# An early-fusion transformer block on one core: the router's stage taken apart and its work put into attention and the first shared expert tiles

## The chip, the core and the metric

The kernel runs on one core of a Trainium2 chip. Its engines are TensorE (PE in the rows; PEld is its loading of weights), VectorE (DVE), ScalarE (ACT), GpSimd (POOL) and SyncE (SP), which here only issues transfers. Each runs its own list of instructions and waits for the others by semaphores. The metric is the time of one execution on the device in microseconds (us); less is better.

## The reference

32 images are cut into 36 patches each and embedded; behind them stand 128 text rows per batch, so that a batch has 164 rows of 256. Attention with 16 heads and a causal mask follows, and then a mixture of experts on 5248 rows: two shared experts see every row, and each row goes to the two of eight routed experts with the largest scores.

```python
h = concatenate([tok(x), txt], axis=1)               # 32 x (36 + 128) x 256
h = h + attn(layernorm(h))
u = layernorm(h)
xn = rmsnorm(u)                                       # times g_shared or g_routed
mlp = lambda x, W1, b1, W2, b2: gelu(x @ W1 + b1) @ W2 + b2    # 256 -> 1024 -> 256
h_s = sum over the 2 shared experts of mlp(xn)
scores = sigmoid(u @ centroids)                       # 8 per row
gpk, i_topk = top_k(scores, 2); gk = gpk / scores.sum()
h_r = sum over the 2 chosen of gk * mlp_chosen(xn)
return h + u + h_s + h_r
```

## The kernel before, in words

Four stages follow each other, each a block that all engines enter and leave together. `front` embeds the patches and splits attention's weights. All large products run as three 16-bit products: an operand is split into a high half (by ScalarE, `W.high` for weights) and a low half (by VectorE, `W.low`), and high x high, high x low and low x high are summed.

`attention` has 64 steps, two groups of eight heads per batch, in a software pipeline of all engines: TensorE multiplies and transposes, ScalarE makes exponents and high halves, VectorE maxima, shifts, low halves, the division and the residual (`residual`, lines 757 and 758), POOL the masked keys `kbd`. The first 8 steps are written out, the rest is a hardware loop of four steps. SyncE stores each batch's rows of the result to DRAM (`h2`) and loads the shared experts' weights.

`router` loads the 41 blocks of 128 rows again, turns the experts' first biases, finds the largest shared weight (`W.largest`, `find_largest`, `find_scales`) and splits these weights, takes the rows' mean and variance (`bn_stats`, then a chain with two powers on POOL), and then runs over the blocks: VectorE writes the normalised block `r_xn` (line 1058) and the layer norm `r_h` (line 1061), TensorE turns it (line 950) and multiplies it by the eight centroids (line 958), POOL adds the shared second biases (line 935), SyncE stores both to DRAM. When all scores are there, the top two, the counts per expert (TensorE, line 976), each row's two slots and gates are worked out on whole tables of 41 x 8 values per partition.

`experts` runs 21 shared tiles of 256 rows (15 `EARLY` ones, 6 late) and 48 routed tiles between them. A shared tile has two units, one per shared expert; a unit is 48 up-projection matmuls (lines 1476 to 1478, `f_ps`) and 48 down-projection matmuls of the unit before (lines 1488 to 1490, `f_y`), and between them at every second unit the four transposes of the next tile (line 1464, `f_t`). ScalarE and VectorE split the turned tile (`split`: `f_xh`, line 1555, and `f_xl`, line 1604) and the hidden values (`f_hf`, line 1563; `f_hh`, line 1611; `f_hl`, line 1613), and VectorE finishes a tile (`finish_early`, line 1619). In the first eight tiles (`SPLIT`) VectorE also looks for the largest weight of the routed experts (`largest`, line 1194, two per unit), which SyncE loads; in the following ones ScalarE and VectorE split these weights (lines 1262 and 1270). From the start of `experts` POOL fetches the 41 blocks of `xn` and sends each row to its two slots in DRAM by indirect transfers (line 1732, 82 of them), from where the routed tiles load. At the end POOL gathers the routed results.

## Time and profile before

| | before |
|---|---|
| time, median of 3 runs | 1858.17 us (1858.1 to 1859.62) |
| the profiled execution | 1857.55 us |
| its span | 1855.8 us |
| busy share of the span: PE, DVE, ACT, POOL | 90%, 72%, 45%, 39% |
| mean granted TensorE clock | 0.944 |
| bytes moved | 163.30 MB, 88 GB/s |

The span is the time from the first to the last recorded instruction. A busy time is the time in which an engine had an instruction in work; matmuls are pipelined, and their ends are modelled, so that the start of one and the start of the next tell more than the length shown. The granted clock is the share of TensorE's full speed: 1.00 is the level of 2.4 GHz and 0.50 that of 1.2 GHz.

### The profile page before, as it was taken

To read this page: it belongs to the slowest core of one execution; us is meant where nothing else is said; L and a number is where in the kernel's file an instruction comes from. 1 tells how busy PE (TensorE), PEld (TensorE's weight loads), DVE (VectorE), ACT (ScalarE), POOL (GpSimd) and SP (SyncE) were. 2 spreads that over 40 slices of the span, in tenths; PEclk is the share of its full clock that TensorE was granted. 3 is DMA by queue.
4 is the path that set the end of the run, shared out by engine and by line. 5 is a ranking of instruction groups with operands and counts; after the bars stand their busy time and mean duration, and the time that the engine had idled before them with its cause. 6 is when DMAs were issued, how large, how long until landed. Compare 5 with 4: busy or idle time off the path is not lost.

```text
span 1855.8 us, 47100 instructions
## 1 busy us (share of the span) xinstructions
PE 1667.8 (90%) x16180; PEld 1385.7 (75%) x16181; DVE 1333.3 (72%) x2671; ACT 831.9 (45%) x1659; POOL 719.5 (39%) x656
## 2 busy tenths in 40 slices
PE   3379999999999996093999999999999999999996
PEld 3357767676676764083888888899989989989885
DVE  2468998989899895696776787665556555655685
ACT  2135555555555552342433575544344434443442
POOL 2187676767767673361762320000000000000476
PEclk9789999999999997555999999999999999999998
DMA  7140001000010001353675563311111111111465
GB/s 209 33 144 30 26 25 45 25 28 25 28 42 25 28 25 36 125 199 106 230 250 181 167 221 124 113 47 51 45 51 46 51 45 50 46 51 45 137 199 168
DMA packets 122250, 163.30 MB, mean 88 GB/s; under 512 B 12104, under 2 KB 108184, under 8 KB 121784
## 3 DMA queue, kind: packets, MB, share of 16 engines
q1 hardware_dynamic: 111640, 135.17, 22.5%
q0 software_dynamic: 9840, 26.88, 4.5%
q10 hardware_dynamic: 720, 0.60, 0.1%
q8 instruction: 30, 0.49, 0.1%
q14 instruction: 20, 0.16, 0.0%
HBM read 99.02 MB, written 63.58 MB: 88 GB/s over the span
## 4 chain that ended last, share of the span: by engine, by line
PE 47%; DVE 2%; DMA 2%; issue 1%; POOL 1%; ACT 0%; POOLq 0%; DVEq 0%; ACTq 0%
PE f_ps L1476 8%; PE f_ps L1478 8%; PE f_ps L1477 8%; PE f_y L1490 8%; PE f_y L1489 8%; PE f_y L1488 8%; PE f_t L1464 2%; DMA f_arena<-y_rows,slot 1%; POOL f_arena L1757 1%; DMA out_dram<-f_arena 0%; DVE f_hl L1613 0%; DVE f_arena L1653 0%; DVE w1r L1270 0%; DVE f_hh L1611 0%; DVE w2r L1270 0%
## 5 line engine op out<-in xcount | busy, mean ns | idle before, releaser
L636 POOL TENSOR_TENSOR kbd<-qk,head_of 128x1312 f16<-128x1312 f16 x130 | 305.8, 2372 | 121.6 <-DVE qk L695 121.6
L1757 POOL DMA_INDIRECT f_arena<-y_rows,slot x82 | 87.5, 1067 | 668.8 <-DMA y_rows<-f_out 639.8
L1563 ACT ACTIVATE f_hf<-f_ps,b1T_r,scale_r 128x256 f32<-128x256 f32 x384 | 196.0, 560 | 303.6 <-PE f_ps L1478 303.6
L1563 ACT ACTIVATE f_hf<-f_ps,b1T_s,scale_s 128x256 f32<-128x256 f32 (+1 forms) x336 | 169.4, 556 | 224.6 <-PE f_ps L1478 194.3
L1476 PE MATMUL f_ps<-f_xh,w1r 128*128 128x256 f16 x768 | 209.3, 273 | 1.2 <-issue 1.2
L1478 PE MATMUL f_ps<-f_xh,w1r 128*128 128x256 f16 x768 | 209.3, 273 | 0.0
L1488 PE MATMUL f_y<-w2r,f_hh 128*128 x768 | 209.3, 273 | 0.0
L1477 PE MATMUL f_ps<-f_xl,w1r 128*128 128x256 f16 x768 | 209.3, 273 | 0.0
L1490 PE MATMUL f_y<-w2r,f_hl 128*128 x768 | 209.3, 273 | 0.0
L1489 PE MATMUL f_y<-w2r,f_hh 128*128 x768 | 209.3, 273 | 0.0
L1488 PE MATMUL f_y<-w2s,f_hh 128*128 128x256 f16 x656 | 179.5, 274 | 4.8 <-DVE f_out L1634 4.8
L1476 PE MATMUL f_ps<-f_xh,w1s 128*128 128x256 f16 (+1 forms) x672 | 180.9, 271 | 2.2 <-DVE f_xl L1604 2.2
L1478 PE MATMUL f_ps<-f_xh,w1s 128*128 128x256 f16 (+1 forms) x672 | 180.8, 271 | 0.0
L1477 PE MATMUL f_ps<-f_xl,w1s 128*128 128x256 f16 (+1 forms) x672 | 180.8, 271 | 0.0
L1489 PE MATMUL f_y<-w2s,f_hh 128*128 128x256 f16 x656 | 179.5, 274 | 0.0
L1490 PE MATMUL f_y<-w2s,f_hl 128*128 128x256 f16 x656 | 179.5, 274 | 0.0
L1626 DVE SCALAR_TENSOR_TENSOR f_out<-f_y,scale_r,f_arena 128x256 f32<-128x256 f32 x96 | 42.0, 479 | 171.4 <-PE f_y L1490 167.7
L1613 DVE SCALAR_TENSOR_TENSOR f_hl<-f_hf,scale_r,f_hh 128x512 f16<-128x512 f32 x192 | 144.2, 751 | 6.9
L1613 DVE SCALAR_TENSOR_TENSOR f_hl<-f_hf,scale_s,f_hh 128x512 f16<-128x512 f32 (+1 forms) x168 | 124.1, 739 | 6.0
L1611 DVE TENSOR_SCALAR f_hh<-f_hf,scale_r 128x512 f16<-128x512 f32 x192 | 93.4, 486 | 43.3 <-ACT f_hf L1563 39.8
L578 ACT ACTIVATE eT_tt<-at_turn 128x512 f16<-128x512 f32 x128 | 69.5, 594 | 100.6 <-PE at_turn L470 96.2
L1611 DVE TENSOR_SCALAR f_hh<-f_hf,scale_s 128x512 f16<-128x512 f32 (+1 forms) x168 | 81.0, 482 | 44.2 <-ACT f_hf L1563 41.8
(305 smaller groups left out, 3996.1 us busy)
## 6 DMA issues: line engine op xcount, KB each, us to landing
f_arena<-in_L_ffn_W_r_dram SPq DMA_DIRECT2D x64, 512.0 KB, 5.1
slot_rows<-attn_zeros SPq DMA_DIRECT2D x16, 784.0 KB, 3.3
f_rows<-slot_rows SPq DMA_DIRECT2D x48, 256.0 KB, 2.7
y_rows<-f_out SPq DMA_DIRECT2D x48, 256.0 KB
f_rows<-xn_rows SPq DMA_DIRECT2D x21, 256.0 KB, 5.2
xn_rows<-r_xn SPq DMA_DIRECT2D x41, 128.0 KB, 1.7
base_rows<-r_h SPq DMA_DIRECT2D x41, 128.0 KB, 1.7
f_sent<-xn_rows POOLq DMA_DIRECT2D x41, 128.0 KB, 4.3
```

Of the source, the lines that this page charges most:

```text
L578: act.activation(to, src, ACT.Copy, scale=E_SCALE).then_inc(S["t_hi"], 1)
L636: last = g.tensor_tensor(kbd[q][:, part], qk[q][:, 1, part].unsqueeze(1).to_broadcast([P, HG, SEQ]), head_of[:].unsqueeze(2).to_broadcast( ...
L1476: pe.matmul(o, w1_at(HI, k, col), xh[:, k, 0:cols], start=k == 0, stop=False)
L1477: pe.matmul(o, w1_at(HI, k, col), xl[:, k, 0:cols], start=False, stop=False)
L1478: mm = pe.matmul(o, w1_at(LO, k, col), xh[:, k, 0:cols], start=False, stop=k == KD - 1)
L1488: pe.matmul(o, hh[q][:, j, col], w2_at(HI, j), start=first and j == 0 and b == 0, stop=False)
L1489: pe.matmul(o, hh[q][:, j, col], w2_at(LO, j), start=False, stop=False)
L1490: mm = pe.matmul(o, hl[q][:, j, col], w2_at(HI, j), start=False, stop=last and j == HJ - 1 and b == count - 1)
L1563: last = act.activation(hf[p % 2][:, j2, 0:cols], pair[p][:, j2, 0:cols], ACT.Gelu, bias=bias_of(2 * p + j2), scale=scale[:, 1:2])
L1611: dve.tensor_scalar(hh[q][:, o, 0:cols], hf[p % 2][:, :, 0:cols], scale[:, 2:3], None, ALU.mult).then_inc(S["staged"], 1)
L1613: dve.scalar_tensor_tensor(hl[q][:, o, 0:cols], hf[p % 2][:, :, 0:cols], scale[:, 2:3], hh[q][:, o, 0:cols], ALU.mult, ALU.subtract).then_ ...
L1757: g.indirect_dma_start(y[q][:, b], None, T["y"][:, :], bass.IndirectOffsetOnAxis(ap=T["slot"][:, which, t:t + 1], axis=0), bounds_check=NT ...
```

## The change

There is no `router` any more. Its parts go to three places.

*Memory.* The 128 KB per partition that will hold the routed experts' weights (`wr`) serve as an arena until those arrive: attention's buffers lie in it, and `Held`, which keeps the 41 blocks of result rows (`V.h2`), their statistics and the norm's vectors. The text rows of batch t are block t and stay where attention wrote them; the 36 patch rows of each batch still go through DRAM (`h2_patch`) and come back as blocks 32 to 40. The normalised rows `xn` lie at the arena's end. The biases are turned in `front`.

*Attention.* SyncE loads the shared weights twice, in raw parts. VectorE does `W.largest` in steps 0 to 7, `find_largest` and `find_scales` in steps 8 and 10, `W.low` in steps 12 to 19, and `bn_stats` of one block (`statistics`) in every batch; ScalarE does `W.high` in steps 11 to 18. Twenty steps instead of eight are written out. At the tail the norm's chain runs for blocks 0 to 7.

*The first eight shared tiles* (units m = 0 to 15, written out). TensorE gets a `point(k)` after the up-projection and one after the down-projection of each unit, for k to 21: the logits of one pair of blocks (4 passes) and the 4 transposes of the next pair. VectorE normalises four blocks per unit (`normed`) in units 0 to 9, takes the patch rows' statistics, and does the top two in units 12 and 13 (`chosen`), the starts in 14 and the gates in 15. ScalarE copies the turned pairs and writes the layer norm (`unbased`), POOL adds the biases (`based`), works out the slots (`slots`) behind unit 14 and then sends all rows straight from `xn`. ScalarE's splits of the last three routed experts' weights, which overwrite `xn`, wait for these sends (`sent_split`).

```diff
+    T["h_text"] = T["held"].h2
...
-            for i in range(2):
+            for i in range(UNROLLED):
...
+                    if live and of_step(s, HIGH_AT):
+                        W.high(act, *of_step(s, HIGH_AT))
...
+                g.wait_ge(S["eps_done"], 1)
+                g.tensor_tensor(V.a[:, c], V.a[:, c], V.minus_half[:, c], ALU.pow).then_inc(S["root_done"], 1)
+                g.wait_ge(S["eps_done"], 2)
+                g.tensor_tensor(V.r[:, c], V.ms[:, c], V.minus_half[:, c], ALU.pow).then_inc(S["root_done"], 1)
...
+                def statistics(b):
+                    dve.wait_ge(S["h2_ready"], b + 1)
+                    dve.bn_stats(row(V.stats, b), row(h_text, b))
...
-                        dve.wait_ge(h2_stored[par], 32 * old)
-                    dve.scalar_tensor_tensor(h2[par][:], turn[1][:, 0:D], back[:, 1:2], hb[par][:], ALU.mult, ALU.add)
+                        dve.wait_ge(h2_stored[par], 16 * old)
+                    dve.scalar_tensor_tensor(row(h_text, b), turn[1][:, 0:D], back[:, 1:2], hb[par][:], ALU.mult, ALU.add)
...
+                    if g == 1 and reached(b, 2):
+                        statistics(b - 2)
+                    if live and of_step(s, 0):
+                        W.largest(dve, *of_step(s, 0))
+                    if live and isinstance(s, int) and s == FIND_AT:
+                        W.find_largest(dve)
+                    if live and isinstance(s, int) and s == SCALE_AT:
+                        W.find_scales(dve)
+                    if live and of_step(s, LOW_AT):
+                        W.low(dve, *of_step(s, LOW_AT))
...
+                    if not live and u == 2:
+                        dve.wait_ge(S["root_done"], 2)
+                        norm_factors(dve, V, GROUP_A, link)
+                        statistics(BATCH - 1)
...
+                def store(b):
+                    sp.wait_ge(S["h2_ready"], b + 1)
+                    sp.dma_start(by_batch[b], h2_p[b % 2][:]).then_inc(h2_stored[b % 2], 16)
+                for b in range(BATCH):
+                    if b % 2 == 0:
+                        sp.dma_start(T["xg"][b // 2 * ZROWS:(b // 2 + 1) * ZROWS, :].rearrange("r d -> (r d)").rearrange("(p q) -> p q", p=P), zeros[:]).then_inc(S["zeroed"], 16)
+                    store(b)
+                    if b == 0:
+                        W.load(sp, 0, True)
+                    if b in (4, 5):
+                        W.load(sp, 1, True, range(2 * (b - 4), 2 * (b - 4) + 2))
...
+                def logits(k):
+                    pe.wait_ge(S["xT_ready"], k + 1)
+                    for n, t in enumerate(blocks_of(k)):
+                        for c in range(KD):
+                            mm = pe.matmul(l_ps[:, t * EXPERTS:(t + 1) * EXPERTS], xT[:, KD * n + c, :], V.cent[:, c, :], start=c == 0, stop=c == KD - 1)
+                    mm.then_inc(S["logits_done"], 1)
+
+                def point(k):
+                    if 1 <= k <= PAIRS:
+                        logits(k - 1)
+                    if k < PAIRS:
+                        pe.wait_ge(S["xn_ready"], k + 1)
+                        for n, t in enumerate(blocks_of(k)):
+                            for c in range(KD):
+                                mm = pe.transpose(p_ps[:, (KD * n + c) * P:(KD * n + c + 1) * P], xn[:, t, c * P:(c + 1) * P], T["ident"][:])
+                        mm.then_inc(S["pair_turned"], 1)
+
+                def count():
+                    pe.wait_ge(S["sel_ready"], 1)
+                    chosen = sel.rearrange("p t e -> p (t e)")
+                    pe.matmul(p_ps[:, 0:TT * EXPERTS], preceding, chosen, start=True, stop=True)
+                    pe.matmul(p_ps[:, TT * EXPERTS:(TT + 1) * EXPERTS], ones, sel_sum, start=True, stop=True)
+                    pe.matmul(l_ps[:, 0:TT * EXPERTS], ones, chosen, start=True, stop=True).then_inc(S["counted"], 1)
 
...
+                    if routing and n:
+                        point(2 * n - 1)
+                    if routing and n == COUNT_UNIT:
+                        count()
...
+                    if routing:
+                        point(2 * n)
...
+                def pair_copied(k):
+                    if 0 <= k < PAIRS:
+                        n = KD * len(blocks_of(k))
+                        act.wait_ge(S["pair_turned"], k + 1)
+                        act.activation(xT[:, 0:n, :].rearrange("p k c -> p (k c)"), p_ps[:, 0:n * P], ACT.Copy).then_inc(S["xT_ready"], 1)
+
+                def unbased(k):
+                    if k < PAIRS:
+                        act.wait_ge(S["xn_ready"], k + 1)
+                        for t in blocks_of(k):
+                            last = act.activation(V.h2[:, t, :], V.h2[:, t, :], ACT.Identity, bias=V.nma[:, t:t + 1], scale=V.opa[:, t:t + 1])
+                        last.then_inc(S["unbased"], 1)
...
+                def routing(t):
+                    def parts(u):
+                        m = SHARED * t + u
+                        pair_copied(2 * m - 1)
+                        for k in (2 * m, 2 * m + 1):
+                            unbased(k)
+                        if m == SCORE_UNIT:
+                            act.wait_ge(S["scaled"], 1)
+                            act.activation(score, rest, ACT.Sigmoid).then_inc(S["scored"], 1)
+                        if m == COUNT_UNIT:
+                            act.wait_ge(S["counted"], 1)
+                            act.activation(pos.rearrange("p t e -> p (t e)"), p_ps[:, 0:TT * EXPERTS], ACT.Copy)
+                            act.activation(cnt.rearrange("p t e -> p (t e)"), l_ps[:, 0:TT * EXPERTS], ACT.Copy).then_inc(S["counts_out"], 1)
+                        pair_copied(2 * m)
...
+                    def sent_split(u):
+                        if u == 0:
+                            act.wait_ge(scattered[q], 32 * (SENT[q][1] - SENT[q][0]))
+                        high(t - SPLIT + 1)(u)
+                    shared_tile(t, SHARED * t, sent_split)
...
+                def finish_direct(t):
+                    dve.wait_ge(S["y_done"], t + 1)
+                    dve.wait_ge(S["base_ready"], t + 1)
+                    if t:
+                        dve.wait_ge(S["stored"], 16 * t)
+                    dve.scalar_tensor_tensor(done[:], y_ps[:], T["scale_s"][:, 4:5], V.h2[:, BLK * t:BLK * (t + 1)], ALU.mult, ALU.add).then_inc(S["y_ready"], 1)
...
+                def normed(k):
+                    if k < PAIRS:
+                        for t in blocks_of(k):
+                            last = dve.tensor_scalar(xn[:, t, :], V.h2[:, t, :], V.mean[:, t:t + 1], V.ar[:, t:t + 1], ALU.subtract, ALU.mult)
+                        last.then_inc(S["xn_ready"], 1)
...
+                def chosen(n):
+                    if n == 0:
+                        dve.wait_ge(S["consts"], 1)
+                        dve.wait_ge(S["scored"], 1)
+                    left = (score, rest)[n]
+                    link(dve.tensor_reduce(most, left, AX, ALU.max))
+                    link(dve.tensor_tensor(pick, left, wide(most), ALU.is_equal))
+                    link(dve.tensor_tensor(pick, pick, order.unsqueeze(1).to_broadcast([P, TT, EXPERTS]), ALU.mult))
+                    link(dve.tensor_reduce(most, pick, AX, ALU.max))
+                    link(dve.tensor_tensor(one[n], pick, wide(most), ALU.is_equal))
...
+                def routing(t):
+                    def parts(u):
+                        m = SHARED * t + u
+                        if m == 0:
+                            dve.wait_ge(S["root_done"], 1)
+                            norm_mean_square(dve, V, GROUP_B, link, S["eps_done"])
+                        if m == 1:
+                            dve.wait_ge(S["root_done"], 2)
+                            norm_factors(dve, V, GROUP_B, link)
+                        for k in (2 * m + 2, 2 * m + 3):
+                            normed(k)
+                        if m == 2:
+                            patch_statistics(range(BATCH, BATCH + 5))
+                        if m == 3:
+                            patch_statistics(range(BATCH + 5, TT))
+                            norm_variance(dve, V, GROUP_C, link, S["eps_done"])
+                        if m == 4:
+                            dve.wait_ge(S["root_done"], 3)
+                            norm_mean_square(dve, V, GROUP_C, link, S["eps_done"])
+                        if m == 5:
+                            dve.wait_ge(S["root_done"], 4)
+                            norm_factors(dve, V, GROUP_C, link)
+                        if m == SCORE_UNIT:
+                            dve.wait_ge(S["logits_done"], PAIRS)
+                            dve.tensor_tensor(rest, l_ps[:, 0:TT * EXPERTS].rearrange("p (t e) -> p t e", e=EXPERTS),
+                                              V.inv_r.unsqueeze(2).to_broadcast([P, TT, EXPERTS]), ALU.mult).then_inc(S["scaled"], 1)
+                        if m in (SCORE_UNIT + 1, SCORE_UNIT + 2):
+                            chosen(m - SCORE_UNIT - 1)
+                        if m == COUNT_UNIT:
+                            starts()
+                        if m == COUNT_UNIT + 1:
+                            gates()
+                        largest(t)(u)
...
+                def based(k):
+                    g.wait_ge(S["unbased"], k + 1)
+                    n = len(blocks_of(k))
+                    own = V.h2[:, 2 * k:2 * k + n]
+                    g.tensor_tensor(own, own, V.b2s[:, 0:1, :].to_broadcast([P, n, D]), ALU.add).then_inc(S["base_ready"], 1)
...
+                for k in range(8, PAIRS):
+                    based(k)
+                slots()
+                R.reduce(g)
+                for q, (lo, hi) in enumerate(SENT):
+                    for t in range(lo, hi):
+                        for which in range(2):
+                            g.indirect_dma_start(T["xg"][:, :], bass.IndirectOffsetOnAxis(ap=T["slot"][:, which, t:t + 1], axis=0),
...
-        router(nc, A, T, w1s, w2s)
-        w1r, w2r = sb("w1r", [P, EXPERTS, 2, KD, HID], F16), sb("w2r", [P, EXPERTS, 2, HJ, D], F16)
-        experts(nc, A, T, w1s, w2s, w1r, w2r, out)
+        experts(nc, A, T, w1s, w2s, wr, out)
```

The first place is TensorE in the second unit of the first tile; `f_t` is the turned next tile, `f_pairs` the turned pair, `f_logits` the scores, and `wr` the arena. Before:

```order
L1476 MATMUL f_ps<-f_xh,w1s 128x256
L1477 MATMUL f_ps<-f_xl,w1s 128x256
L1478 MATMUL f_ps<-f_xh,w1s 128x256
L1464 MATMUL f_t<-ident,f_rows 128x128 x4
L1488 MATMUL f_y<-w2s,f_hh 128x256
L1489 MATMUL f_y<-w2s,f_hh 128x256
L1490 MATMUL f_y<-w2s,f_hl 128x256
```

and in the changed kernel:

```order
L1392 MATMUL f_ps<-f_xh,w1s 128x256
L1393 MATMUL f_ps<-f_xl,w1s 128x256
L1394 MATMUL f_ps<-f_xh,w1s 128x256
L1363 MATMUL f_logits<-wr 128x8 x4
L1373 MATMUL f_pairs<-ident,wr 128x128 x4
L1356 MATMUL f_t<-ident,wr 128x128 x4
L1404 MATMUL f_y<-w2s,f_hh 128x256
L1405 MATMUL f_y<-w2s,f_hh 128x256
L1406 MATMUL f_y<-w2s,f_hl 128x256
```

The four passes and four transposes of a point stand between the up-projection and the next tile's transposes; another point follows the down-projection.

The second place is VectorE between two steps of attention, in the written-out part: the division of one step (`at_v`), and the shift of the scores by their maximum (`at_scores`), which opens the next. Before:

```order
L742 RECIPROCAL inv<-at_v 128x8
L742 RECIPROCAL inv_p<-at_v 36x8
L746 TENSOR_TENSOR attn_o<-at_v,inv 128x128
L746 TENSOR_TENSOR attn_o_p<-at_v,inv_p 36x128
L732 REGISTER_ALU
L733 TENSOR_TENSOR e_tt<-at_scores,top 128x1024
L734 TENSOR_TENSOR e_p<-at_scores_p,top 128x16x36
```

and in the changed kernel, with the arena as `wr`:

```order
L863 RECIPROCAL wr<-at_v 128x8
L863 RECIPROCAL wr<-at_v 36x8
L867 TENSOR_TENSOR wr<-at_v,wr 128x128
L867 TENSOR_TENSOR wr<-at_v,wr 36x128
L877 BN_STATS wr<-wr 128x6
L1097 SCALAR_TENSOR_TENSOR w2s<-wr,scale_s,w2s 128x1024
L854 TENSOR_TENSOR wr<-at_scores,wr 128x1024
L855 TENSOR_TENSOR wr<-at_scores_p,wr 128x16x36
```

The row statistics and the low half of a part of the shared weights now stand between the division and the shift.

The third place is VectorE in a unit of the first eight tiles: hidden halves, a tile's finish (`f_out`) and the maxima of routed weights (`top_r`). Before:

```order
L1611 TENSOR_SCALAR f_hh<-f_hf,scale_s 128x512
L1613 SCALAR_TENSOR_TENSOR f_hl<-f_hf,scale_s,f_hh 128x512
L1619 SCALAR_TENSOR_TENSOR f_out<-f_y,scale_s,f_out 128x512
L1194 TENSOR_REDUCE top_r<-f_arena 128x1 x2
L1611 TENSOR_SCALAR f_hh<-f_hf,scale_s 128x512
L1613 SCALAR_TENSOR_TENSOR f_hl<-f_hf,scale_s,f_hh 128x512
```

and in the changed kernel, in unit 12:

```order
L1576 TENSOR_SCALAR f_hh<-f_hf,scale_s 128x512
L1578 SCALAR_TENSOR_TENSOR f_hl<-f_hf,scale_s,f_hh 128x512
L1586 SCALAR_TENSOR_TENSOR f_out<-f_y,scale_s,wr 128x512
L1680 TENSOR_REDUCE wr<-wr 128x41
L1681 TENSOR_TENSOR wr<-wr 128x328
L1682 TENSOR_TENSOR wr<-wr 128x328
L1683 TENSOR_REDUCE wr<-wr 128x41
L1684 TENSOR_TENSOR wr<-wr 128x328
L1686 SCALAR_TENSOR_TENSOR wr<-wr 128x328
L1036 TENSOR_REDUCE top_r<-f_arena 128x1 x2
L1576 TENSOR_SCALAR f_hh<-f_hf,scale_s 128x512
L1578 SCALAR_TENSOR_TENSOR f_hl<-f_hf,scale_s,f_hh 128x512
```

Six operations on the score tables now stand between the tile's finish and the maxima, ahead of the next unit's hidden halves.

## Rows read from the trace of the kernel before

**Rows 1.** Windows by stage: us, busy (instructions) by engine, PEclk, DMA share, GB/s.

```profile
93.50:735.60 642.10, 612.52 (x6864) 437.14 (x6864) 554.62 (x1283) 332.69 (x707) 450.92 (x366) 0.97 0.10 37
735.60:871.35 135.75, 53.75 (x257) 50.67 (x257) 102.01 (x228) 46.07 (x102) 50.94 (x55) 0.50 0.40 129
871.35:1191.50 320.15, 318.14 (x2892) 284.38 (x2892) 239.66 (x348) 163.57 (x288) 112.13 (x122) 0.99 0.57 190
```

**Rows 2.** Timeline at the seam: start us, us, engine, line, operation, tile [idle before <-releaser].

```profile
735.12 0.47 DVE L758 SCALAR_TENSOR_TENSOR h_p<-at_turn,attn_back,hb_p 36x256 f32<-36x256 f32 x1
738.22 0.34 SPq L890 DMA_DIRECT2D b_rows_s<-in_L_ffn_b_s_dram  x1
...
868.82 1.11 PE L1464 MATMUL f_t<-ident,f_rows 128*128 128x128 f32 x4 [17.27 <-DMA f_rows<-xn_rows]
869.97 0.60 ACT L1555 ACTIVATE f_xh<-f_t 128x512 f16<-128x512 f32 x1 [27.42 <-PE f_t L1464]
871.35 0.40 PE L1476 MATMUL f_ps<-f_xh,w1s 128*128 128x256 f16 x1 [1.42 <-DVE f_xl L1604]
```

**Rows 3.** Windows, one batch of attention.

```profile
442.61:461.87 19.26, 18.87 (x216) 13.46 (x215) 17.31 (x41) 10.35 (x22) 13.64 (x12) 1.00 0.03 9
```

**Rows 4.** Timeline of one batch, three engines; last, VectorE's waits from 200 to 600.

```profile
444.11 0.75 DVE L734 TENSOR_TENSOR e_p<-at_scores_p,top 128x576 f32<-128x576 f32 x1
...
445.01 0.53 PE L437 MATMUL at_scores_p<-kbd,qk 128*128 128x288 f16 x3
...
452.74 0.44 ACT L585 ACTIVATE xT<-at_x 128x328 f16<-128x328 f32 x1 [4.50 <-PE at_x L445]
...
459.79 0.77 PE L437 MATMUL at_v<-v_t,eT_tt 128*128 128x17 f16 x24 [0.17 <-DVE eT_pp L696]
...
DVE inv L742 <- PE at_v L437: 17.5, 42, 0.6
```

**Rows 5.** Groups of VectorE instructions (count, busy, mean ns); then two timeline rows.

```profile
L1194 DVE TENSOR_REDUCE top_r<-f_arena 128x1024 f32 x24 | 28.0, 1207 | 0.0
...
L1270 DVE SCALAR_TENSOR_TENSOR w1r<-f_arena,gains_r,w1r 128x1024 f32 x10 | 12.4, 1277 | 0.0
...
60.42 5.33 DVE L207 BATCH_NORM_STATS2 ln_stats<-h_text 128x6 f32<-128x256 f32 x16
...
750.97 0.16 DVE L1210 TENSOR_REDUCE pair_s<-top_s 128x2 f32<-128x4 f32 x1
```

**Rows 6.** A turned tile in the chain of waits; TensorE's timeline in the router.

```profile
905.32 0.44 PE f_t L1464 x4
...
787.38 0.67 PE L950 MATMUL r_ps<-ident,r_xn 128*128 128x128 f32 x2
787.84 0.86 PE L958 MATMUL r_ps<-r_cent,r_xT 128*128 128x8 f32 x4
788.55 0.67 PE L950 MATMUL r_ps<-ident,r_xn 128*128 128x128 f32 x2
```

**Rows 7.** Groups of VectorE instructions, by form.

```profile
L1613 DVE SCALAR_TENSOR_TENSOR f_hl<-f_hf,scale_s,f_hh 128x512 f16<-128x512 f32 x160 | 120.2, 751 | 5.7
L1611 DVE TENSOR_SCALAR f_hh<-f_hf,scale_s 128x512 f16<-128x512 f32 x160 | 78.0, 487 | 43.9 <-ACT f_hf L1563 41.8
...
L1083 DVE TENSOR_TENSOR r_pick<-r_rest,r_most 128x328 f32<-128x328 f32 x1 | 0.5, 500 | 0.0
```

**Rows 8.** Timeline of VectorE and of POOL in the router.

```profile
800.84 0.40 DVE L1061 TENSOR_SCALAR r_h<-r_h,r_opa,r_nma  x1
...
801.49 0.81 DVE L1061 TENSOR_SCALAR r_h<-r_h,r_opa,r_nma  x1
...
801.42 0.73 POOL L935 TENSOR_TENSOR r_h<-r_h,r_b2s 128x256 f32 x1 [1.91 <-DVE r_h L1061]
```

**Rows 9.** Timeline of POOL in the shared tiles.

```profile
906.60 1.01 POOL L1732 DMA_INDIRECT slot_rows<-f_sent,slot  x1 [0.30 <-issue]
907.91 0.98 POOL L1732 DMA_INDIRECT slot_rows<-f_sent,slot  x1 [0.30 <-issue]
```

More of the change, by code:

```diff
@@ L42, with __init__, take @@
 STAT = D + 2
+PB = P // BATCH
+PATCH_BLOCKS = NPATCH // PB
+EXPERTS, SHARED, TOP = 8, 2, 2
+HID = 1024
+HJ = HID // P
+TILE = 256
+BLK = TILE // P
+NT = (TOP * TOKENS + EXPERTS * (TILE - 1)) // TILE
+GROUPS = -(-TOKENS // TILE)
+RMS_EPS = 1.1920929e-07
+X_SCALE = 1024.0
+GROUP_A = slice(0, 8)
+GROUP_B = slice(8, BATCH)
+GROUP_C = slice(BATCH, TT)
+class Arena:
+    def __init__(self, wr, first):
+        self.flat, self.at = wr[:].rearrange("p e w c -> p (e w c)"), 2 * first
+    def take(self, shape, dtype=F32):
+        count = 1
+        for c in shape[1:]:
+            count *= c
+        wide = 2 if dtype in (F32, I32) else 1
+        own = self.flat[0:shape[0], self.at:self.at + count * wide]
+        self.at += -(-count * wide // 16) * 16
+        own = own if dtype == F16 else own.bitcast(dtype)
+        if len(shape) == 2:
+            return own
+        names = "abcd"[0:len(shape) - 1]
+        return own.rearrange(f"p ({' '.join(names)}) -> p {' '.join(names)}", **dict(zip(names, shape[1:])))
@@ L1165, in of, with load @@
         return tensor[e] if isinstance(e, int) else tensor[bass.ds(e, 1)].rearrange("a b c -> (a b) c")
-    def load(self, sp, e, second):
-        for part in range(self.PARTS):
-            before = self.count if second else 0
+    def load(self, sp, e, second, parts=range(PARTS)):
+        for part in parts:
             if second:
```

729 lines of the change are left out of this document (333 added, 396 removed).

## The prediction

> **What bounds the kernel now.** I first cut the span into stages and read each one's busy times [rows 1]. TensorE is busy 612.5 of attention's 642.1 us and 318.1 of 320.2 us in the 15 early shared tiles, but only 53.8 of the 135.75 us of the router, at a granted clock of 0.50. So the seam between the last attention step and the first expert matmul is the one place where the engine that does the work idles.
>
> The timeline at the seam gives its ends [rows 2]: the last residual on VectorE ends at 735.12+0.47 = 735.59, the next stage's first loads go out at 738.22 (they wait until the last rows have landed), the first tile is turned at 868.82, and the first up-projection starts at 871.35. From residual to matmul: 135.76 us.
>
> Attention needs more care, since TensorE looks full there. One batch takes 19.26 us, with VectorE busy 17.31 [rows 3]. The dependence is read from neighbours in the timeline [rows 4]: VectorE's shifted patch exponents end at 444.11+0.75 = 444.86, and the patch scores that need them start on TensorE at 445.01; in the batch's other half TensorE waits 0.17 us at 459.79 for VectorE's `eT_pp`. VectorE in turn idles 19.26−17.31 = 1.95 us of a batch; its longest wait there, for TensorE's `at_v`, is 17.5 us in 42 waits, two in each of 21 batches, 0.42 each. I read those waits as round trips: TensorE can start the work waited for only after VectorE's earlier output. An instruction put between two VectorE steps shifts the whole round.
>
> In the shared tiles a unit (half a tile: one shared expert) takes 320.15/30 = 10.67 us, and TensorE idles 2 us in all 30. Anything added to TensorE there adds its own length, anything on other engines only once they fall behind.
>
> **The change part by part.** The sum is made against the profiled execution, 1857.55 us (span 1855.8, 1.75 outside it); the median is 0.6 higher.
>
> *The seam* loses loads, maxima, splits, statistics, 41 turned blocks and slots. What stays after the last residual: norm factors and one row of statistics on VectorE, which end before the store of the patch rows lands (2.63 us, 735.59 to 738.22 [rows 2]). Then two normalising passes of 0.40 [rows 8], four transposes 1.11, ScalarE's high half 0.60 and VectorE's low half, which ends at 871.35, 0.78 after the high half [rows 2]; with some 0.3 of hand-over, 2.63+0.8+1.11+0.60+0.78+0.3 = 6.2. Term: 6.2−135.76 = **−129.5**. If VectorE's second pair and variance lie in the way it is 5 us less, if nothing waits for the store 2 more: −131 to −124.
>
> *Attention* gets new VectorE work, which by the reading above passes through in full: 8 maxima of 1.2 us [rows 5], some under the first steps' slack, 7; some 17 tiny operations of 0.16, 2.5; 8 low halves at 1.28 plus about 0.5 each in conflict with POOL, 14; 30 row statistics, 5.33/16 = 0.33 each, with its wait 0.38, 11.5. Term: **+35**. ScalarE's eight high halves cost nothing: ScalarE idles 4.50 us in a row in each batch ahead of `xT` [rows 4], and by the low half's 1.28 I estimate a high half at no more. Without that cover they would add 8×1.28 = 10. If VectorE's 1.95 us of idle per batch took most of it, +14 would be left; with every low half doubled and the code of 20 written-out steps late at times, +50. I take the sum because of the 0.15 and 0.17 us between VectorE's outputs and TensorE's use of them [rows 4].
>
> *TensorE in the first eight tiles* gets 82 transposes and 164 logit passes. Four transposes take 0.44 at full clock [rows 6]: 82×0.11 = 9.0. At half clock two transposes and four passes repeat every 1.17 us (788.55 to 789.72), and two transposes take 0.46 of that (787.38 to 787.84), so a pass is 0.71/4 = 0.178; the passes' own row gives 0.86/4 = 0.215. At full clock half of the latter, 0.107: 17.5. The three count matmuls, 1.5. Term: **+28**. Bounds: passes at a quarter of a transpose's columns, 0.067 each, 20; passes that are no faster at full clock (0.178), 38.
>
> *New waits in tiles 6 to 9.* VectorE needs per unit four pairs of 0.751+0.487 = 4.95, a split or finish of the same form 0.75 [rows 7] and two maxima 2.4 [rows 5]: 8.1. With normalising passes it has 9.6 against TensorE's 10.67 plus 1.7 of inserted passes, and keeps up. In the units of the top-2 six or seven operations of 0.50 [rows 7] come on top: 11.1 to 11.6 against 10.67, so it falls behind by 0.5 to 1 in each of four, and the counts go from TensorE over ScalarE to VectorE and POOL within one unit. Behind each late piece the next down matmuls queue. Term: **+8**, by 2 (queues of two units take it up) and 20 (each of six units loses a round trip of 3).
>
> *The scatter* moves from the start of the shared tiles behind the slots. Two sends stand 1.31 us apart [rows 9]: 82×1.31 = 107. The slots are ready some 7.5 us after the eighth tile, so it ends 115 us after it; the weight split that overwrites the last sent rows starts six tiles later, 6×21.3+7 = 135. Nothing waits, with 20 us to spare: 0. SP's stores and weight loads lie beside; the DMA share in these tiles was 0.57 [rows 1], and the fetches of sent rows and reloads of tiles are gone.
>
> Sum: 1857.55−129.5+35+28+8 = 1799.05; with the 0.6 of the median, **1799**.
>
> **A rule against it.** In the router a normalising pass of 0.40 us took 0.81 when POOL's add ran beside it (801.49 with 801.42 [rows 8]); both ended within 0.15 us of each other. The change puts such adds of POOL beside VectorE's most loaded stretch. The Trainium skill, "SBUF — State Buffer", section "SBUF: two separate sides", says that VectorE and GpSimd share a port pair as an exclusive lock, the second to start being blocked whole, for VectorE's two-port modes and for two SBUF inputs against a GpSimd operation that reads SBUF. By that rule, the pair above agreeing, every pass could wait out a POOL add, and the time would be that of the first rival.
>
> **The rivals.**
> 1. VectorE bounds the first eight tiles. POOL has 21 adds of two blocks (2×0.73 [rows 8], 30 us) and some 20 slot operations (14). If VectorE waits out all 44, it has 10×9.6+6×11.5+44 = 209 us against TensorE's 16×10.67+28 = 199; bunched in single units that is +14 more than forecast: 1813, and 1843 if no unit has slack. For it: the 0.81 row. Against: with 9.6 of 12.4 us busy VectorE can lose 2.8 in each of the first ten units before TensorE notices, and POOL's adds there are two of 1.46 per unit.
> 2. Attention's additions vanish in VectorE's idle: 1.95×32 = 62 us idle against 35 added. 1799−35 = 1764. For it: the size. Against: the 0.15 and 0.17 us.
> 3. The seam does not close: the first tile waits for something else that lasts, such as the patch rows' reload, the last weight halves, or the norm's chain over POOL at attention's tail. With 30 to 60 us of it: 1829 to 1859, the upper end being "no change".
> 4. Slower: the scatter outlasts its cover. If a send takes longer in a row of 82 than in a pair, 7.5+82x exceeds 135 from x = 1.55, and the gain of 59 is gone from x = 2.28; at 2.4 us the last split is 69 late: 1868. For it: before, a fetch lay between the pairs, so the trace has no long row of sends. Against: 1.31 within a pair, and a send's own 1.01.
>
> **How the numbers follow.** Main case 0.62, its own range 1783 to 1816 (bounds of the terms, not all at one end); rival 1 0.17, rival 2 0.10, rival 3 0.07 (0.02 of it within 0.2%, 0.01 above), rival 4 0.04 (all slower). A change under 0.2%, 3.7 us, is about what a measurement of this kernel cannot tell from none. Faster 0.93, same 0.02, slower 0.05. For 8 in 10 the range takes the main case and most of rivals 1 and 2's near ends: 1771 to 1829.
>
> **What would show it.** The seam: first `f_ps` matmul some 6 us after the last residual, no stretch at clock 0.50 but a short start. Attention: the first 10 batches longer by some 24 us together, the later ones 19.6 instead of 19.26; if they stay at 19.26, rival 2. First eight tiles: 171 us become about 207, with TensorE's waits some 10 in sum; waits for `f_hl` or `f_xl` spread over all units mean rival 1. Sends 1.3 us apart and no ScalarE wait before the last three splits; otherwise rival 4. From the ninth tile's middle to the end, the time should be as before: 1191.5−871.35−171 = 149 us of early tiles and the same routed part. I would be wrong by most if attention's loop has slack that its tight neighbours hide, or if VectorE's order stalls TensorE in every unit.

## The result and the profile after

| | before | after |
|---|---|---|
| time, median | 1858.23 us (4 runs) | 1809.45 us (4 runs, 1806.32 to 1814.76) |
| ratio, 95% interval | | 0.9741 [0.9729, 0.9754] |
| profiled execution, its span | 1857.55, 1855.8 us | 1814.76, 1813.0 us |
| mean granted clock | 0.944 | 0.966 |

The kernel became 48.8 us faster by the medians; 59 were forecast. The profiled execution happens to be the slowest of the four, so its span fell by 42.8 only. The stages of that execution (attention, the seam, the early shared tiles), in the windows that answer to [rows 1] (us, busy time of PE, PEld, DVE, ACT and POOL, granted clock, DMA share, GB/s):

```profile
95.28:787.35 692.07, 626.75 (x6864) 444.33 (x6864) 589.43 (x1360) 343.06 (x715) 462.51 (x370) 0.95 0.10 36
787.35:793.71 6.36, 1.12 (x5) 0.73 (x5) 4.14 (x16) 1.36 (x2) 1.24 (x2) 0.50 0.35 118
793.71:1150.80 357.09, 349.00 (x3143) 312.46 (x3144) 283.87 (x448) 198.24 (x355) 145.34 (x138) 0.99 0.47 156
```

The router's 135.75 us are 6.36 now. But attention became some 50 us longer and the early tiles 37, at equal numbers of attention matmuls. The timeline at the seam answers to [rows 2]:

```profile
786.88 0.47 DVE L893 SCALAR_TENSOR_TENSOR wr<-at_turn,attn_back,wr 36x256 f32<-36x256 f32 x1
789.94 1.82 DVE L1664 TENSOR_SCALAR wr<-wr 128x256 f32<-128x256 f32 x4 [1.99 <-PEq L542]
791.17 1.12 PE L1356 MATMUL f_t<-ident,wr 128*128 128x128 f32 x4 [4.74 <-DVE wr L1664]
792.33 0.60 ACT L1477 ACTIVATE f_xh<-f_t 128x512 f16<-128x512 f32 x1 [9.60 <-PE f_t L1356]
793.71 0.39 PE L1392 MATMUL f_ps<-f_xh,w1s 128*128 128x256 f16 x1 [1.42 <-DVE f_xl L1569]
```

The residual ends at 787.35, VectorE begins the next stage at 789.94 (2.6 us later, as before), and the steps behind are those that the prediction added up. One of its signs did not show: the granted clock is at 0.50 not for a short start only, but through the whole seam and 5.7 us into the first tile.

Where attention's time went is read batch by batch, from the start of one text residual (line 757 before, 892 after) to the next. The last residual ended at 735.59 before and at 787.35 after, 51.8 us later:

| piece of attention | before | after | more | forecast term |
|---|---|---|---|---|
| start of the span to attention's first POOL operation | 93.49 | 95.28 | 1.8 | 0 |
| to the first residual, and batches 1 to 3 (the maxima) | 107.7 | 119.9 | 12.2 | 7 |
| batch 4 (small operations, reduction over partitions) | 19.4 | 31.4 | 12.0 | 2.5 |
| batches 5 to 8 (low halves) | 76.7 | 95.8 | 19.1 | 14 |
| batches 9 to 31 (row statistics alone) | 437.5 | 444.1 | 6.6 | 11.5 for all 30 |

Batch 4 shows something that the prediction did not cost at all. The timeline of POOL and of TensorE there:

```profile
211.41 0.72 POOL L790 TENSOR_TENSOR wr<-h_patch,bo 36x256 f32<-36x256 f32 x1
218.02 0.38 POOL L1040 PARTITION_ALL_REDUCE big_all_s<-big_s  x1 [5.89 <-issue]
225.51 4.70 POOL L749 TENSOR_TENSOR wr<-wr,head_of 128x1312 f16<-128x1312 f16 x2 [7.11 <-DVE wr L816]
...
230.26 0.90 PE L548 MATMUL at_scores_p<-wr 128*128 128x288 f16 x3 [9.67 <-POOL wr L749]
```

The all-reduce itself is 0.38 us, but POOL does nothing else from 212.1 to 225.5. In the 5.89 us ahead of it POOL waits for nothing that the profile shows; the 7.11 us behind it are put down to VectorE's keys (line 816), which ended at 212.0, so that name is wrong. The masked keys come late, and TensorE stands for 9.67 us.

The low halves show a second thing, in one batch's timeline of VectorE and TensorE:

```profile
306.71 1.68 DVE L1097 SCALAR_TENSOR_TENSOR w1s<-wr,gains_s,w1s 128x1024 f16<-128x1024 f32 x1
...
301.04 0.66 PE L586 MATMUL at_turn<-ident,wr 128*128 128x128 f32 x4
310.34 0.54 PE L548 MATMUL at_scores_p<-wr 128*128 128x288 f16 x3 [1.93 <-DVE wr L855]
311.44 1.12 PE L586 MATMUL at_turn<-ident,wr 128*128 128x128 f32 x4
```

TensorE waits 1.93 us for the shifted exponents, as the prediction had it, and then the same four transposes take 1.12 us in place of 0.66: the granted clock has gone to 0.50 for some us. This does not follow every such wait. In this execution all four batches with low halves have a stretch at 0.50, in the other runs with the same halves and the same waits one, two or four of them.

In the eighth tile (VectorE, POOL, TensorE) stands the third:

```profile
982.48 0.73 DVE L1696 COPY wr<-wr 128x8 f32<-128x8 f32 x1
988.65 0.98 DVE L1576 TENSOR_SCALAR f_hh<-f_hf,scale_s 128x512 f16<-128x512 f32 x1
989.67 1.25 DVE L1578 SCALAR_TENSOR_TENSOR f_hl<-f_hf,scale_s,f_hh 128x512 f16<-128x512 f32 x1
...
988.43 0.92 POOL L1840 TENSOR_TENSOR wr<-wr 128x328 f32<-128x328 f32 x1
989.43 0.94 POOL L1842 TENSOR_TENSOR wr<-wr 128x328 f32<-128x328 f32 x1
...
996.18 0.28 PE L1392 MATMUL f_ps<-f_xh,w1s 128*128 128x256 f16 x1 [4.13 <-DVE f_xl L1569]
```

Beside POOL's slots a copy of 8 columns takes 0.73 us, and the hidden halves 0.98 and 1.25 in place of 0.49 and 0.75 [rows 7]; TensorE then waits 4.13 us.

### The profile page after: what moved, and what is told of

The parts are those of the page before. It is cut to its first block, busy times and chain, and to the rows that moved or that the text cites. A ratio compares the mean times of both kernels' runs of the same rounds, so it can differ in the third digit from the quotient of the medians.

```text
span 1813.0 us, 45039 instructions
## 1 busy us (share of the span) xinstructions
PE 1663.3 (92%) x16182; PEld 1372.7 (76%) x16183; DVE 1314.6 (73%) x2636; ACT 831.7 (46%) x1634; POOL 711.8 (39%) x622
## 4 chain that ended last, share of the span: by engine, by line
PE 47%; DVE 4%; issue 2%; POOL 2%; DMA 1%; ACT 0%; POOLq 0%; DVEq 0%; SPq 0%; ACTq 0%
PE f_ps L1392 7%; PE f_ps L1394 7%; PE f_ps L1393 7%; PE f_y L1406 7%; PE f_y L1405 7%; PE f_y L1404 7%; POOL f_arena L1884 2%; PE f_t L1356 1%; DVE f_hl L1578 1%; PE f_logits L1363 1%; DVE f_hh L1576 1%; DMA out_dram<-f_arena 1%; PE f_pairs L1373 1%; DVE wr L1097 0%; DMA f_arena<-y_rows,slot 0%
## 5 line engine op out<-in xcount | busy, mean ns | idle before, releaser
L749 POOL TENSOR_TENSOR wr<-wr,head_of 128x1312 f16<-128x1312 f16 x130 | 305.6, 2370 | 142.0 <-DVE wr L816 142.0
L1392 PE MATMUL f_ps<-f_xh,wr 128*128 128x256 f16 x768 | 209.3, 273 | 0.2 <-issue 0.2
L1404 PE MATMUL f_y<-wr,f_hh 128*128 x768 | 209.3, 273 | 0.0
L1394 PE MATMUL f_ps<-f_xh,wr 128*128 128x256 f16 x768 | 209.3, 273 | 0.0
L1406 PE MATMUL f_y<-wr,f_hl 128*128 x768 | 209.3, 273 | 0.0
L1393 PE MATMUL f_ps<-f_xl,wr 128*128 128x256 f16 x768 | 209.3, 273 | 0.0
L1405 PE MATMUL f_y<-wr,f_hh 128*128 x768 | 209.3, 273 | 0.0
L689 ACT ACTIVATE wr<-at_turn 128x512 f16<-128x512 f32 (+1 forms) x256 | 119.8, 519 | 135.0 <-PE at_turn L581 94.7
L817 DVE SCALAR_TENSOR_TENSOR wr<-at_turn,wr 128x512 f16<-128x512 f32 (+1 forms) x256 | 138.9, 582 | 4.8 <-ACT wr L689 4.7
L1578 DVE SCALAR_TENSOR_TENSOR f_hl<-f_hf,scale_s,f_hh 128x512 f16<-128x512 f32 (+1 forms) x168 | 128.0, 762 | 6.0
L692 ACT ACTIVATE wr<-wr,attn_back 128x1024 f32<-128x1024 f32 (+1 forms) x128 | 123.2, 963 | 9.9 <-DVE wr L855 9.2
```

Source lines behind the costliest of these rows:

```text
L692: return act.activation(t, t, ACT.Exp, scale=back[0:t.shape[0], 0:1])
L749: last = g.tensor_tensor(kbd[q][:, part], qk[q][:, 1, part].unsqueeze(1).to_broadcast([P, HG, SEQ]), head_of[:].unsqueeze(2).to_broadcast( ...
L817: return dve.scalar_tensor_tensor(to, src, factor, high, ALU.mult, ALU.subtract)
L1392: pe.matmul(o, w1_at(HI, k, col), xh[:, k, 0:cols], start=k == 0, stop=False)
L1393: pe.matmul(o, w1_at(HI, k, col), xl[:, k, 0:cols], start=False, stop=False)
L1394: mm = pe.matmul(o, w1_at(LO, k, col), xh[:, k, 0:cols], start=False, stop=k == KD - 1)
```

## The experiments

The theory: the seam closed as forecast, and the 10 us missing are attention's, from a POOL that is out of service around an all-reduce and from the clock that falls behind some of TensorE's waits. The rivals: the additions only cost their length, the written-out code is slow, or VectorE bounds the first eight tiles. Every run is the changed kernel with the edit shown, unless it says otherwise; ratios are to the kernel before, with their 95% intervals. Differences in us are to the changed kernel's median of 1809.45, whose own executions spread over 8.4 us.

**The reduction without POOL.**

```diff
+ sp.wait_ge(W.S["bigs"], 1)                      # after the store of batch 2
+ sp.dma_start(big_rows.rearrange("(p c) -> p c", c=3), W.big[:]).then_inc(S["big_out"], 16)
+ sp.wait_ge(S["big_out"], 16)
+ sp.dma_start(all_rows, big_rows.partition_broadcast(P)).then_inc(S["big_out"], 16)
- if isinstance(s, int) and s == FIND_AT + 1:
-     W.reduce(g)
+ dve.wait_ge(S["big_out"], 32)                   # step 10, ahead of find_scales
+ dve.tensor_reduce(W.big_all[:], all_rows.rearrange("p (q c) -> p c q", c=3), AX, ALU.max)
```

> The maximum over partitions of the shared weights goes through DRAM (two transfers by SyncE and one VectorE reduction of 128x384) in place of POOL's all-reduce in step 9 of attention; nothing else changes. Theory A (POOL gives nothing else between 212.1 and 225.5 us around that all-reduce, the masked keys come late, and TensorE waits 9.7 us for them and then runs at half clock for a stretch): the batch of 31.4 us falls to 20 to 22, and the time from 1809 to 1797 to 1801. Rival B (that batch is long because of the small operations that set the scales and of code written out 20 steps long): within 3 us of 1809.

1797.30 us, 0.9678 [0.9659, 0.9697]: 12.2 less, in the window of theory A. Batch 4 takes 213.62 to 235.23 = 21.6 us in place of 31.4, by the residuals in VectorE's timeline:

```profile
213.62 0.48 DVE L893 SCALAR_TENSOR_TENSOR wr<-at_turn,attn_back,wr 128x256 f32<-128x256 f32 x1 [0.30 <-PE at_turn L551]
235.23 0.48 DVE L893 SCALAR_TENSOR_TENSOR wr<-at_turn,attn_back,wr 128x256 f32<-128x256 f32 x1 [0.30 <-PE at_turn L551]
```

The two batches behind it hold the same work and differ in the clock, and so price it (windows; the granted clock is third from the right, the DMA share second):

```profile
235.23:257.44 22.21, 18.98 (x218) 13.47 (x218) 20.37 (x44) 12.51 (x24) 15.72 (x12) 1.00 0.14 50
257.44:280.89 23.45, 20.31 (x218) 14.30 (x217) 20.65 (x43) 12.60 (x24) 16.87 (x12) 0.93 0.25 82
```

With two low halves each, 22.21 us at full clock and 23.45 at a mean of 0.93: 1.24 us for a stretch at 0.50. The DMA share does not make the difference: the next batch, at a share of 0.01, takes 22.21 us again. Against the 19.39 that the later runs show without low halves, a low half at full clock costs 2.82/2 = 1.41 us. In the changed kernel's profile batches 5 to 8 are 95.8−4×19.39 = 18.2 us longer than that: the eight low halves are 11.3 of it, and the clock, 0.91 on average from 250 to 345 us, is the other 7. The 7 belongs to this execution: in the profiles of the two runs with the slots moved, whose attention is the same, these batches take 91.5 us, which leaves 2.7 for the clock.

**The low halves in two pieces each.**

```diff
- W.low(dve, *of_step(s, LOW_AT))
+ W.low(dve, *PARTS[(s - LOW_AT) // 2], (s - LOW_AT) % 2)    # 512 of 1024 columns per step
```

> Each low half of the shared weights is done in two pieces of 512 columns in two steps (steps 12 to 27, 28 steps written out), so that the same VectorE work stands in smaller pieces ahead of the shift. Theory A (a low half of 1.3 to 1.7 us in one step makes TensorE wait 1.9 us, and the granted clock then falls to 0.50 for a stretch, which costs about as much again): the stretches at 0.50 between 250 and 345 us go, and the time falls by 5 to 8, to 1801 to 1804. Rival B (the additions cost their own length and what POOL's port takes, in whatever pieces): 1808 to 1811, since the work is the same and eight more instructions are issued.

1811.08 us, 0.9746 [0.9730, 0.9762]: no gain; theory A missed, and the time is at the end of rival B's window. Eight batches of 21.14 us at full clock now follow, three of them 1.2 to 1.5 longer with a stretch at 0.50. The pieces take 0.74 and, beside POOL, 1.16 us, together more than a whole, and TensorE still waits up to 1.4 us. So smaller pieces neither saved the work nor kept the clock up.

**The low halves on POOL.**

```diff
- W.low(dve, *of_step(s, LOW_AT))
+ act.activation(src, src, ACT.Copy, scale=factor)           # step 11, 13, ... then the high half
+ g.tensor_tensor(to(1), src, to(0), ALU.subtract)           # step 12, 14, ... behind doubled()
```

> The eight low halves go from VectorE to POOL, one per batch in steps 12 to 26, at the place where POOL waits 3.9 us for the next keys; ScalarE scales the raw part first and then takes the high half. Theory A (VectorE's queue ahead of the shift sets the round of attention, so an operation there costs its length and, through the clock, more; POOL's wait is free): the four batches of 23.5 to 25.3 us become eight of 19.4 to 19.8, and the time falls by 14 to 18 from 1809, to 1791 to 1795. Rival B (POOL's operation blocks VectorE's on their common port, or delays the keys): the eight batches take 20.5 or more each, and the time is 1800 or more.

This run and the one with pieces also take a high half in every second step only, load the second expert's parts one per batch, and write out 28 steps.

1792.69 us, 0.9647 [0.9631, 0.9664]: 16.8 less, as theory A says. One batch in POOL's timeline, and the window that answers to 0.91:

```profile
267.81 0.67 POOL L773 TENSOR_TENSOR wr<-wr,attn_one 128x288 f16<-128x288 f16 x1 [1.72 <-DVE wr L819]
268.44 2.13 POOL L1106 TENSOR_TENSOR w1s<-wr,w1s 128x1024 f16<-128x1024 f32 x1
272.35 4.70 POOL L749 TENSOR_TENSOR wr<-wr,head_of 128x1312 f16<-128x1312 f16 x2 [1.79 <-DVE wr L818]
...
250.00:345.00 95.00, 92.16 (x1053) 65.59 (x1051) 85.81 (x204) 60.87 (x119) 77.37 (x59) 1.00 0.13 44
```

POOL needs 2.13 us where VectorE needed 1.28 to 1.68, and it costs attention nothing: it still waits 1.79 us for the next keys. The batches take 19.39 us, the clock is 1.00.

**Both together.** 

> The edits of the two runs before this one together: the maximum over partitions through DRAM, and the low halves on POOL. If the two costs are apart from each other, the gains add: 1779 to 1786. If both only fill the same slack of POOL, the gain is that of the larger alone: 1791 or more.

1785.19 us, 0.9611 [0.9594, 0.9627]: 24.3 less than the changed kernel, of 28.9 that the two gave apart, and in the window for gains that add. The 4.6 us that are missing are no more than what stretches at 0.50 make of the same code: from attention's first POOL operation to the first up-projection the changed kernel's profile takes 698.4 us, that of the run with the slots behind the gates 692.8. That each edit alone saved part of such stretches, which they cannot save twice, is argued, not shown.

**No split on VectorE and POOL.** The maxima, scales and low halves go; ScalarE writes copies.

```diff
- W.largest(...); W.find_largest(dve); W.find_scales(dve); W.low(...); W.reduce(g)
- W.high(act, *of_step(s, HIGH_AT))
+ W.both(act, *of_step(s, HIGH_AT))        # both halves = the raw part, scale_s = 1
```

> Left out: VectorE's and POOL's part in the shared weights (maxima, scales, low halves; the scales are 1 and ScalarE writes both halves as copies, so the output is not the reference's). Row statistics stay. Theory A (the split's pieces, with the waits and clock that follow from them, are all of attention's excess over the first nine batches): these batches fall from 192 to about 155 us, the time from 1809 to 1767 to 1772. Rival B (part of the excess is the arena or the longer written-out code): 1776 or more, with the first batches still some us longer than in the kernel before.

1773.15 us, 0.9542 [0.9526, 0.9558]: 36.3 less, 1 above the window of theory A. The first residual comes at 144.6 us and nearly all batches are 19.3 to 19.6 long from the first, in the 20 written-out steps as in the loop: the split is the excess, and long written-out code is none. What is left over the kernel before, 600.2 against 590.8 us from the first residual to the last, is 9.5 for the row statistics and the tail.

**The logits twice.**

```diff
- for c in range(KD):
+ for c in (0, 1, 0, 1):
```

> Each block's logits are multiplied twice into the same place, 164 passes more on TensorE in the first six tiles, and the same result. Theory A (TensorE bounds these tiles, and a pass costs 0.105 us, by 26.53 minus 21.40 us a tile less 16 transposes of 0.11): the tiles 1 to 4 grow from 26.53 to 29.9, the time by 17, to 1826. Rival B (VectorE, held up by POOL on their port, bounds them): they stay under 28, the time under 1818.

1827.68 us, 0.9840 [0.9824, 0.9857]: 18.2 more, where theory A has 17. Two finishes in VectorE's timeline, each waiting for TensorE's down-projection:

```profile
825.50 0.75 DVE L1586 SCALAR_TENSOR_TENSOR f_out<-f_y,scale_s,wr 128x512 f32<-128x512 f32 x1 [3.77 <-PE f_y L1406]
855.61 0.75 DVE L1586 SCALAR_TENSOR_TENSOR f_out<-f_y,scale_s,wr 128x512 f32<-128x512 f32 x1 [5.09 <-PE f_y L1406]
```

The second to fifth tile grow from 26.53 to 30.11 us each, 3.58/32 = 0.112 a pass (a point's logits are four matmul instructions, which the profile shows as eight passes). TensorE bounds these tiles; the prediction's first rival does not hold there.

**The slots later (two runs).** First, POOL waited for the gates before it began the slots, with the routed experts' all-reduce still behind them:

```diff
+ g.wait_ge(S["gates_done"], 2)            # first line of slots()
```

> POOL begins the slots only when VectorE has done the gates, 20 us later. Theory A (beside POOL's slot operations VectorE's hidden halves take 0.75 to 1.25 us in place of 0.48 to 0.75, and the tiny copies 0.73 in place of 0.17, and this is what makes TensorE wait 4.1 us in the eighth tile): that tile falls from 27.4 to 22 to 23, the sends end some 20 us later, near the last split that waits for them, and the time is 1803 to 1807. Rival B (VectorE's own list in units 14 and 15 is too long with or without POOL): the eighth tile stays at 26 to 27, time 1808 to 1812.

1821.85 us, 0.9814 [0.9797, 0.9830]: 12.4 more, outside both windows, and no verdict on the eighth tile, since the edit queued a second cost. VectorE's scales wait for the all-reduce, which POOL now starts late:

```profile
1003.36 0.25 POOL L1848 CAST slot<-wr 128x82 int32<-128x82 f32 x1
1009.87 0.38 POOL L1040 PARTITION_ALL_REDUCE big_all_r<-big_r  x1 [6.26 <-issue]
```

Its input was ready at 991.6, and again 6.26 us pass ahead of it, behind the last operation of the slots. So in a second run the two change places:

```diff
- slots()
- R.reduce(g)
+ R.reduce(g)
+ slots()
```

> In the first eight tiles POOL does the routed experts' all-reduce ahead of the slots instead of behind them, so that the slots move from 979 to 996 us to behind 1003, out of VectorE's units 14 and 15, and the all-reduce no longer waits for them. Theory A (the slots beside VectorE's tiny copies and hidden halves make the eighth tile long): the eighth tile falls from 27.4 to 22.5 to 24, the ninth and tenth, where the slots then run beside the weight split, grow by 1 to 4 together, and the time is 1805 to 1809. Rival B (VectorE's own list in units 14 and 15 is too long with or without POOL): the eighth tile stays over 26, and the time is 1809 to 1813.

1814.32 us, 0.9769 [0.9754, 0.9784]: 4.9 more, above both windows. The eighth tile falls from 27.37 to 22.86 us, as theory A says, and VectorE's and POOL's timelines show why:

```profile
973.98 0.48 DVE L1576 TENSOR_SCALAR f_hh<-f_hf,scale_s 128x512 f16<-128x512 f32 x1
974.49 0.75 DVE L1578 SCALAR_TENSOR_TENSOR f_hl<-f_hf,scale_s,f_hh 128x512 f16<-128x512 f32 x1
...
998.17 1.10 DVE L1576 TENSOR_SCALAR f_hh<-f_hf,scale_s 128x512 f16<-128x512 f32 x1
999.31 1.25 DVE L1578 SCALAR_TENSOR_TENSOR f_hl<-f_hf,scale_s,f_hh 128x512 f16<-128x512 f32 x1
...
986.74 0.97 POOL L1832 COPY wr<-wr 128x328 f32<-128x328 f32 x1
997.74 6.89 POOL L1835 TENSOR_TENSOR wr<-wr 128x328 f32<-128x328 f32 x6 [10.03 <-issue]
```

The halves are short while POOL is idle and long once the slots run; the ninth tile grows from 22.1 to 27.7, so the cost moves with them. The slots' additions also start 10.03 us after the copy ahead of them. That copy itself stands right behind the all-reduce and waits for nothing. And the sends end late: ScalarE's last split waits 13.1 us for them, and the last tile before the routed ones grows by 10. Some 25 us of delay thus use up the cover whose loss was the prediction's fourth rival; in the changed kernel the last send starts at 1117.3 and that split at 1134.4 without a wait.

**All three edits.** 

> The two edits in attention (maximum through DRAM, low halves on POOL) and the all-reduce ahead of the slots together. By theory A of the run before this one 1780 to 1784; by its rival 1785 to 1789.

1787.76 us, 0.9620 [0.9607, 0.9633]: in the rival's window, and not better than 1785.19.

**An addition of one column on POOL at the end.** In the profiles of the last two kernels, those with the all-reduce ahead of the slots, POOL made its first mask at 1.5 us; in all others at 8 to 9. In these two the additions of the slots are POOL's last work but for copies and transfers, in all others an all-reduce is.

```diff
+ g.memset(small[:], 0.0); g.tensor_tensor(small[:], small[:], small[:], ALU.add)   # behind the last send
```

> The run with both edits in attention (1785.2 us), plus one addition of a single column on POOL behind the last send, where POOL is idle for hundreds of us. Theory A (POOL keeps the code of the all-reduce and that of its other operations apart and is out of service for 6 to 10 us whenever it changes over; an execution starts with what the one before left, so that all kernels that end behind an all-reduce begin with 8 us in which POOL's first mask is not made, while the two that ended behind an addition began with 1.5): the mask at the start is made at 1.5 us in place of 8 to 9, and the time falls by 5 to 7, to 1778 to 1780. Rival B (the start of those two executions was short for another reason): the mask stays at 8 to 9 us and the time at 1784 to 1787.

> The kernel before, plus the same addition of a single column on POOL behind its last send. By theory A of the run before this one it starts 6 to 7 us sooner too, 1850 to 1853; by rival B it stays within 2 us of 1857.6.

1777.73 us, 0.9564 [0.9551, 0.9577], 7.5 less than without it; and the kernel before with it 1851.64 us, 0.9960 [0.9947, 0.9974], 7.1 less than the kernel before measured beside it (1858.72). POOL's first mask in the changed kernel, and in the first of these two, where the addition itself comes 8.22 us after its input, in an idle time (in the second the mask is at 1.51, and the addition waits 11.36 us):

```profile
8.69 0.28 POOL L1914 TENSOR_SCALAR_AFFINE_SELECT ident<-ident 128x128 f32<-128x128 f32 x1 [7.68 <-issue]
```

```profile
1.50 0.29 POOL L1940 TENSOR_SCALAR_AFFINE_SELECT ident<-ident 128x128 f32<-128x128 f32 x1 [0.49 <-POOL ident L1938]
...
1091.76 0.18 POOL L1897 TENSOR_TENSOR f_small<-f_small 128x1 f32<-128x1 f32 x1 [8.22 <-issue]
```

So POOL pays 5.8 to 11.4 us between an all-reduce and its additions or masks, in both directions, and the state passes from one execution to the next: all four kernels that end behind additions begin with the mask at 1.5, all nine others with 8.0 to 9.0. That it is code being changed over is the likeliest reading, but no row shows it. The two runs with the all-reduce ahead of the slots had this gain at their start without seeking it: attention began at 88 us in them, and at 93.5 to 95.4 in the nine with the late mask. So their times, 4.9 and 2.6 us more, flatter that order: less this gain of some 6 to 7 us it costs 9 to 12. The run with both edits and the addition, 1777.73 us, is the fastest of those that leave nothing out.

## Why the prediction was right, and where it was off

*The seam*: forecast −129.5, measured 6.36−135.76 = −129.4, by the steps named. Rival 3 did not occur.

*Attention* is the mis-sized term: +35 forecast, 51.8 measured in the profiled execution. That VectorE's additions go through was right (a low half costs 1.41 us at full clock, and nothing on POOL), so rival 2 fell. The failed step is "some 17 tiny operations of 0.16, 2.5": it counted VectorE's operations around the reduction and not POOL's reduction. I had read that the all-reduce takes 0.4 us, and in the kernel before POOL idles 12.2 us ahead of it and 17.0 behind it, so the trace there hid the price:

```profile
751.79 0.39 POOL L1198 PARTITION_ALL_REDUCE big_all_s<-big_s  x1 [12.23 <-DVE big_s L1214]
769.18 6.98 POOL L925 TENSOR_TENSOR r_a<-r_var,r_minus_half 128x41 f32<-128x41 f32 x1 [17.00 <-DVE r_var L1041]
```

With the all-reduce between POOL's other operations batch 4 grew by 12.0; with the reduction through DRAM 9.8 of that are gone, and the 2.2 left are about the 2.5 forecast. The Trainium skill, "GPSIMD Engine Reference", section "2.1 Instruction dispatch", says that the first call after new code is loaded onto GpSimd's cores pays about 6 us, which no instruction in the profile shows. The 5.89 and 6.26 us ahead of the all-reduce agree; the 7.11 to 11.36 us on the way back are longer.

The second omission is the clock: the sum took every added us once, and some of TensorE's waits cost up to as much again in stretches at 0.50, 7 us of batches 5 to 8 in the profiled execution and 2.7 in two others. The low halves' 14 lies between the 11.3 that they cost at full clock and the 14.0 to 18.2 with the clock: too much for the conflict with POOL, which lengthened every second one by 0.4 and not each by 0.5, and nothing for the clock. That it lies so near is in part luck. The row statistics were sized too high: 6.6 us in 23 batches, where 0.38 each would be 8.7. The maxima's row, 12.2 in place of 7, holds 0.9 of statistics (by the run without the split) and one stretch at 0.50, 1.25; the other 10.0 are 8 maxima of 1.26, so they found none of the slack that I gave them in the first steps.

*TensorE's points*: 28 forecast; 82×0.11+164×0.112+1.5 = 28.9 by the doubled logits. The lower bound of 0.067 a pass is not a quarter of the 0.11 used for a transpose, and no row shown gives it; the sum did not use it. *New waits*: 8 forecast. The early tiles, from the first up-projection to the first routed one, grew by 37.4 (320.2 to 357.6), which leaves 8.5, mostly where the prediction put it: the seventh tile grew by 2.3 and the eighth by 6.1. But it is not VectorE's list alone: 4.5 of it left the eighth tile together with POOL's slots, so that the sum came out is in part luck. The mechanism of rival 1 is real in the units where the slots run, and does not bound the second to fifth tiles. (Its working has two slips: a unit with normalising passes needs 8.1+1.6 = 9.7, not 9.6, and its 209 and 199 are 10 apart, with no step to its 14.)

*The scatter*: sends 1.40 us apart in place of 1.31, and the cover held, as forecast. From the first routed matmul to the end the time fell by 2.6, which no term had: 0.9 up to VectorE's last operation and 1.7 behind it. No run tells why.

## What to carry to other kernels

Before a step is moved beside other work, look at what the idle time around it hid: an operation that the profile shows as 0.4 us can hold its engine for 13 when it now stands between others. Price a wait of TensorE once for itself, and allow for as much again for the granted clock that may fall behind it, and give work to the engine that has idle time at that place, even where it is slower there. When a serial stage is spread over busy ones, look for engines that lengthen each other's operations (here VectorE and POOL) in the units that are full already.

## What the runs showed of the hardware

- POOL is out of service 5.8 to 6.3 us ahead of a partition all-reduce that follows other operations, and 7.0 to 11.4 us ahead of its next addition or mask; a copy right behind the all-reduce did not wait. The price passes to the next execution: an addition of one column at the end saved 7 us, in the kernel before as in the changed kernel with both edits.
- VectorE's copy of 8 columns takes 0.17 us alone (in the run with the slots behind the gates) and 0.73 beside POOL's 328-column operations; a hidden half 0.48 and up to 1.10.
- Behind some waits of 1.4 to 1.9 us in attention TensorE's granted clock fell to 0.50, behind others of the same length it did not; one such stretch cost 1.24 us of a batch.
